# Four result buffers, the router's bias added once a layer, and rows staged by halves in a graph network with experts

## The chip, the core and the metric

The kernel runs on one core of a Trainium2 chip. Its time is the device time of one execution in microseconds. Before the change three runs took 1678.58, 1679.40 and 1682.12 us, median 1679.4. The five engines are TensorE (PE, its weight loads PEld), VectorE (DVE), ScalarE (ACT), GpSimd (POOL) and SyncE (SP, which issues transfers). Each has one instruction stream, and semaphores order them against each other.

## The reference

3125 nodes, 103,125 edges, 128 features in and out, 256 hidden, three layers, four weak and four strong experts, of which each node takes two.

```python
h = jnp.maximum(_layernorm(x), 0.0) @ W_in + b_in
for l in range(3):
    agg = segment_sum(h[src], dst) / deg
    logits = concatenate([h, agg]) @ router_W[l] + router_b[l]
    vals, idx = top_k(logits, 2)
    gates = softmax(vals)
    weak   = relu(agg @ weak_W[l] + weak_b[l])                     # 4 experts
    sh     = relu(agg @ strong_W1[l] + strong_b1[l])               # 4 experts, 512 wide
    strong = sh @ strong_W2[l] + strong_b2[l]
    moe = sum of gate * expert over the two chosen
    h = h + sigmoid(h @ conf_W[l] + conf_b[l]) * moe
out = x + (h @ W_out + b_out)
```

## The kernel before

Nodes lie in 25 blocks of 128 rows. The work comes in stages; a barrier (`join`) stands only at the end of a layer.

**Projection and graph.** Block by block PE transposes the normalised rows, projects them, transposes the projection and forms the part of the router's logits that comes from h (`logits_of_block`, L145). There the bias of the router is a third product: a row of ones (`ones_row`, L96) by the bias row. ScalarE keeps the logits in `h_logits` (L133). When its 25 blocks are done, VectorE makes the keys from which POOL and PE build the adjacency matrix, which goes to `at_scratch`.

**Phase A of a layer.** The adjacency comes back block by block (`load`, L1156, into `at_in_sb`, 800 KB a block). PE aggregates, VectorE chooses the two experts of each node (`choose`, `place`), and POOL scatters a copy of the aggregated row for each of the two into `slot_inputs`, sorted by expert, with the node's destination and its gate behind the 256 values.

**Phase B.** The sorted rows are taken in units of 256 (two halves of 128), each of one expert; a weak expert's units come first. Rows of four units are held in `x_rows` (in `phase_buffer`); SyncE loads a unit's rows (`rows`, L1203) when the unit four back is gated (`y_final`). Every operand of a product is split in a high and a low part, and three products are formed. Per unit, with s the half:

- ScalarE `stage_rows` (L1377) copies both halves of the unit two ahead into `x_now` (the tile `hT`), in one instruction, when both halves of the unit one ahead are transposed (`xT_done`).
- PE `transposes` (L1707, the products at L1710) turns half s of the unit one ahead; ScalarE `upper` (L1372) copies its high part out of PSUM, VectorE `lower` (L1565) subtracts the low part.
- PE multiplies: a weak unit has six products a half (L1724), a strong unit four groups of six into `unit_bank` (L1734), the activations of ScalarE (L1398, L1399) with VectorE's low part (L1599), then four groups of six (L1752).
- VectorE `result` (L1570) adds the expert's bias into `y_sb`, a ring of two units in the tile `stage`; ahead of it `sent` (L1590) waits until the scatter of the unit two back has landed (`y_out`). Then `gated` (L1575) copies the destinations and multiplies both halves by their gates, with a maximum for weak experts (L1585; strong L1587).
- POOL (L1286) scatters each half to `token_results` as it is gated. It takes units in pairs, so an odd number of units is filled up by one more.

The streams of the engines are written out by hand in program order; `hold` is a wait and a counter. At the stage's end SyncE starts the first two loads of adjacency for the next layer (`load_first`, L1225) and then waits for the last scatters.

**Phase C, the refresh.** SyncE fetches the first result of a block (L948), POOL adds the second by an accumulating transfer (L957), in four buffers; VectorE adds them to h (`combine`, L961) and makes the low part (L1624) after ScalarE's high part (L1418); PE transposes (L142) and forms the logits. After the third layer a last stage does the same with the output projection.

## Time and profile before

| | before |
|---|---|
| profiled execution | 1678.59 us, span 1677.0 |
| median of three runs | 1679.4 us |
| PE | 1334.7 us, 80% |
| PEld | 1053.6 us, 63% |
| DVE | 992.1 us, 59% |
| ACT | 869.1 us, 52% |
| POOL | 572.8 us, 34% |

The page's slices of the span, 42 us each (busy tenths; PEclk the granted clock in tenths):

```profile
PE   3998898995899935994889994579489998469836
DVE  6458899993466645563536664556345666456534
ACT  1247777774566613762466761346246675236501
PEclk9999999997999979996589997999559999699955
```

The layers can be told apart by ACT's and PEclk's pattern: from slice 10 phase A, from slice 14 phase B, around slice 19 the refresh with a clock of 5 to 6, and so again. The expert stages lie at about 611 to 764, 1036 to 1180 and 1440 to 1590 us. Timelines give the start of an instruction, its length, and in brackets how long its engine had been idle and what released it; a pair merged into one row has "x2". Register work and waits of a stream are not shown as busy and appear as "issue", or under the name of a semaphore checked last.

### The profile page before, as it was taken

What the parts mean: (1) busy time and instruction counts of PE and PEld (TensorE: products, weight loads), DVE (VectorE), ACT (ScalarE), POOL (GpSimd) and SP (SyncE); (2) the same over time, 40 slices, a digit from 0 to 9 for tenths busy, and PEclk for the clock granted to TensorE, in tenths of its full rate; (3) what the DMA queues carried; (4) which work ended last, traced back from release to release, by engine and by line L of the source; (5) the groups of instructions that cost most, each with busy time, mean ns of one, the idle gap of its engine ahead of it and who ended that gap; (6) DMA issues with size and microseconds to landing.
All of it is one profiled execution on the core that took longest, in us unless ns stands there. A gap on an engine that the chain in (4) does not pass through costs nothing. (4 is left out here: it accounts for less than half of the span.)

```text
span 1677.0 us, 43269 instructions
## 1 busy us (share of the span) xinstructions
PE 1334.7 (80%) x7959; PEld 1053.6 (63%) x7959; DVE 992.1 (59%) x4120; ACT 869.1 (52%) x1963; POOL 572.8 (34%) x675
## 2 busy tenths in 40 slices
PE   3998898995899935994889994579489998469836
PEld 2854444443677725994767773579477776359824
DVE  6458899993466645563536664556345666456534
ACT  1247777774566613762466761346246675236501
POOL 6324566301132224333312222543322223353322
PEclk9999999997999979996589997999559999699955
DMA  2005766776565424225446652432545553342255
GB/s 66 5 3 149 192 168 171 176 204 181 181 209 198 155 67 126 82 76 130 90 157 206 200 173 61 134 109 85 136 101 193 201 199 128 93 134 76 84 127 110
DMA packets 140458, 223.70 MB, mean 133 GB/s; under 512 B 32585, under 2 KB 107361, under 8 KB 140362
## 3 DMA queue, kind: packets, MB, share of 16 engines
q1 hardware_dynamic: 108378, 167.00, 34.2%
q0 software_dynamic: 31984, 55.64, 12.1%
q8 instruction: 33, 0.54, 0.1%
q14 instruction: 63, 0.52, 0.1%
HBM read 130.47 MB, written 94.08 MB: 134 GB/s over the span
## 5 line engine op out<-in xcount | busy, mean ns | idle before, releaser
L1683 PE MATMUL bank<-h_parts,shared 128*128 128x512 f32 x1875 | 485.7, 407 | 27.4 <-ACT shared L1311 27.4
L1683 PEld LDWEIGHTS bank<-h_parts,shared 128*128 128x128 f32 x1875 | 341.6, 191 | 91.3 <-issue 27.6
L1286 POOL DMA_INDIRECT token_results<-stage,dest x180 | 180.4, 1002 | 307.2 <-DVE stage L1587 143.4
L1267 POOL DMA_INDIRECT slot_inputs<-phase_buffer,slot_now x150 | 150.5, 1003 | 383.4 <-DVEq L1511 275.1
L1311 ACT ACTIVATE shared<-at_in_sb 128x640 fp32r<-128x640 f16 x375 | 242.6, 725 | 3.3 <-issue 1.6
L600 DVE TENSOR_SCALAR oh_m<-iota_m,key_m 128x400 f16<-128x400 f16 x980 | 234.9, 318 | 8.3 <-PE bank L701 6.5
L701 PE MATMUL bank<-oh_m,oh_s 128*128 128x400 f16 x980 | 199.7, 335 | 19.6 <-DVE oh_m L600 8.8
L1710 PE MATMUL bank<-identf,hT 128*128 128x128 f32 x360 | 69.3, 296 | 122.7 <-ACT hT L1381 67.0
L701 PEld LDWEIGHTS bank<-oh_m,oh_s 128*128 128x128 f16 x980 | 85.5, 97 | 112.4 <-issue 65.4
L495 ACT ACTIVATE oh_s<-bank 128x512 f16<-128x512 f32 x250 | 143.2, 597 | 2.6 <-PE bank L715 2.3
L142 PE MATMUL bank<-identf,h_new 128*128 128x128 f32 x200 | 66.3, 435 | 95.5 <-DVE h_new L972 84.9
L482 ACT ACTIVATE piece<-bank 128x400 f16<-128x400 f32 x196 | 99.2, 506 | 64.9 <-PE bank L701 51.3
L1572 DVE TENSOR_TENSOR stage<-bank,bias 128x256 f32 x174 | 71.2, 421 | 100.4 <-PE bank L1724 56.8
L1710 PEld LDWEIGHTS bank<-identf,hT 128*128 128x128 f32 x360 | 42.9, 149 | 133.2 <-issue 133.0
L430 POOL DMA_DIRECT2D ed<-in_edges x96 | 108.2, 1131 | 44.5 <-issue 44.5
L1734 PE MATMUL bank<-shared,w_hi 128*128 128x256 f32 x608 | 112.0, 287 | 6.7 <-DVE shared L1567 6.7
L1325 ACT ACTIVATE phase_buffer<-bank 128x256 f32<-128x256 f32 x75 | 28.9, 385 | 169.8 <-PE bank L1655 169.8
L1374 ACT ACTIVATE shared<-bank 128x256 fp32r<-128x256 f32 x180 | 64.8, 387 | 100.0 <-PE bank L1710 70.2
L1752 PE MATMUL bank<-w_hi,shared 128*128 128x256 f32 x608 | 112.6, 285 | 0.0
L1398 ACT ACTIVATE phase_buffer<-bank,b_sb 128x256 f32<-128x256 f32 x152 | 72.6, 478 | 68.7 <-PE bank L1734 68.0
L142 PEld LDWEIGHTS bank<-identf,h_new 128*128 128x128 f32 x200 | 35.6, 214 | 109.3 <-DVE h_new L972 89.9
L1381 ACT ACTIVATE hT<-phase_buffer 128x512 f32 (+1 forms) x93 | 58.7, 632 | 86.6 <-DMA phase_buffer<-slot_inputs 55.1
(198 smaller groups left out, 2567.9 us busy)
## 6 DMA issues: line engine op xcount, KB each, us to landing
at_in_sb<-at_scratch SPq DMA_DIRECT2D x75, 800.0 KB, 4.6
slot_inputs<-fill SPq DMA_DIRECT2D x24, 1161.0 KB, 9.3
phase_buffer<-slot_inputs SPq DMA_DIRECT2D x96, 258.0 KB, 2.8
at_scratch<-piece SPq DMA_DIRECT2D x25, 800.0 KB, 4.2
stage<-in_pieces SPq DMA_DIRECT2D x60, 256.0 KB
phase_buffer<-token_results SPq DMA_DIRECT2D x48, 128.0 KB, 2.4
phase_buffer<-token_results POOLq DMA_DIRECT2D x48, 128.0 KB, 3.2
y_got<-token_results SPq DMA_DIRECT2D x24, 128.0 KB, 2.4
```

What stands on the lines that cost most here:

```text
L142: last = nc.tensor.transpose(bank[6 + u][:, k * P:(k + 1) * P], h_new[:, u, k * P:(k + 1) * P], identf[:])
L430: pool.dma_start(ed[:, par, g * CH:(g + 1) * CH, :], edges[bass.ds(first, CAP), :].rearrange("(p k) two -> p k two", k=CH)).then_inc(ed_in ...
L495: nc.scalar.activation(oh_s[:, half, GRP * g:GRP * (g + 1)].rearrange("p c n -> p (c n)"), bank[6 + g % 2][:], ACT.Relu).then_inc(hot_s_re ...
L600: last = nc.vector.tensor_scalar(oh_m[:, gi % HOTS, c], iota_m[:], key_m[:, par, s:s + 1], None, ALU.is_equal)
L701: last = nc.tensor.matmul(bank[gi % 4][:, 0:MW], oh_s[:, half, gi * CH + c], oh_m[:, gi % HOTS, c], start=(c == 0), stop=(c == CH - 1))
L1267: nc.gpsimd.indirect_dma_start(out=slot_x[:], out_offset=bass.IndirectOffsetOnAxis(ap=slot_now[0:rows, v % 2, k:k + 1], axis=0), in_=agg_o ...
L1286: nc.gpsimd.indirect_dma_start(out=results[:], out_offset=bass.IndirectOffsetOnAxis(ap=dest[:, p, s:s + 1], axis=0), in_=y_sb[:, p, s], in ...
L1311: last = nc.scalar.activation(at_r[:, u].rearrange("p s d -> p (s d)")[:, cols], at[:, cols], ACT.Copy)
L1683: last = nc.tensor.matmul(bank[u][:, 0:2 * H], at_r[:, slot, s, :], h_parts[:, s].rearrange("p k f -> p (k f)"), start=(a + s == 0), stop= ...
L1710: last = nc.tensor.transpose(bank[x_bank[s]][:, k * P:(k + 1) * P], x_now[:, s, k * P:(k + 1) * P], identf[:])
L1734: last = nc.tensor.matmul(bank[unit_bank[f]][:, 0:TOK], w[:, NWEAK + KH * (e - NWEAK) + k, f * P:(f + 1) * P], a[:, k].rearrange("p s n -> ...
L1752: last = nc.tensor.matmul(bank[3 + s][:, 0:H], a[:, f, s * P:(s + 1) * P], w[:, q, cols], start=(f + j == 0), stop=(f == KF - 1 and j == 2))
```

## The change

Five things change together.

- `y_sb` becomes a ring of four units (`YRING`), laid over `at_in_sb`, which phase B doesn't use otherwise. VectorE waits by `ring_free` at the start of a unit for a count that POOL raises (`landed`), two units behind its scatters. POOL takes units in fours; missing ones are filled up with destinations out of bounds (`nowhere`, `pad`).
- The gates move from VectorE to ScalarE (`gate`), one activation with a scale per row for each half, at the end of a unit, behind the bias add of that half (`y_ready`).
- Rows are staged by halves, half s as soon as half s of the unit one ahead is transposed.
- The router's bias is loaded to all rows and added to `h_logits` by VectorE in one instruction at the start of phase A; the third product goes.
- `load_first` moves into phase C, behind the first four fetches and a wait for all scatters. The scatter of a layer's last block takes all 128 rows, the missing ones out of bounds.

```diff
@@ logits_of_block
-                nc.tensor.matmul(bank[4 + u][:, 0:NE1], hT[:, u, k, :],
-                                 route_sb[:, bass.ds(layer, 1), k, :].rearrange("p o e -> p (o e)"),
-                                 start=(k == 0), stop=False)
-            nc.tensor.matmul(bank[4 + u][:, 0:NE1], ones_row[:],
-                             route_b_sb[:, bass.ds(layer, 1)].rearrange("p o e -> p (o e)"), start=False, stop=True
-                             ).then_inc(hl_done, 1)
+                last = nc.tensor.matmul(bank[4 + u][:, 0:NE1], hT[:, u, k, :],
+                                        route_sb[:, bass.ds(layer, 1), k, :].rearrange("p o e -> p (o e)"),
+                                        start=(k == 0), stop=(k == KH - 1))
+            last.then_inc(hl_done, 1)
...
@@ tiles
-            y_sb = stage_f[:].rearrange("p (u s f) -> p u s f", u=2, s=2)
+            y_sb = at_in_sb[:].rearrange("p u s d -> p (u s d)")[:, 0:4 * YRING * H].bitcast(F32).rearrange(
+                "p (u s f) -> p u s f", u=YRING, s=2)
...
@@ SyncE
+                def phase_c(l):
+                    for v in range(GOT):
+                        fetch_block(sp, y_got, l, v, v, P)
+                    every_quad_sent()
+                    load_first(l + 1)
+                    with sp.Fori(1, (NB - 1) // GOT) as i:
+                        for v in range(GOT):
+                            fetch_block(sp, y_got, l, GOT * i + v, v, P)
+                    fetch_block(sp, y_got, l, NB - 1, 0, LROWS)
...
@@ GpSimd, phase B
-                    with pool.Fori(0, pairs) as i:
-                        for p in range(2):
+                    def landed(q, quads_so_far):
+
+                        hold(pool, y_out[q], 32 * quads_so_far + 16)
+                        pool.sem_inc(y_free, 1)
+
+                    with pool.Fori(0, quads) as i:
+                        for q in range(YRING):
+                            U = YRING * i + q
+                            landed((q + 2) % YRING, quads_before + i + q // 2)
                             for s in range(2):
...
+                    landed(2, quads_before + quads)
...
@@ ScalarE, phase B
+                    def gate(e, G, U, s):
+
+                        hold(act, y_ready, 2 * G + s + 3)
+                        y = y_sb[:, bass.ds(U % YRING, 1), s].rearrange("p o f -> p (o f)")
+                        scale = x_rows[:, bass.ds(U % RING, 1), s, H + 1:H + 2].rearrange("p o f -> p (o f)")
+                        nc.scalar.activation(y, y, ACT.Relu if e < NWEAK else ACT.Copy, scale=scale).then_inc(y_final, 1)
 
                     def unit(e, G, S, U):
                         X = G + l
                         if e < NWEAK:
                             for s in range(2):
+                                stage_rows(X + 2, U + 2, s)
                                 hold(act, y_done, 2 * G + s + 1)
                                 upper(X + 1, s)
-                                if s == 0:
-                                    stage_rows(X + 2, U + 2)
+                            for s in range(2):
+                                gate(e, G, U, s)
                             return
...
                         for s in range(2):
                             upper(X + 1, s)
-                        stage_rows(X + 2, U + 2)
+                        for s in range(2):
+                            stage_rows(X + 2, U + 2, s)
+                        for s in range(2):
+                            gate(e, G, U, s)
...
@@ VectorE, phases A and B
+                    hold(dve, hl_kept, NB * (l + 1) + 2)
+                    nc.vector.tensor_tensor(h_logits[:], h_logits[:],
+                                            route_b_sb[:, bass.ds(l, 1)].to_broadcast([P, NB, NE1]), ALU.add)
...
                     def unit(e, G, S, U):
                         X = G + l
+                        ring_free(U)
+                        nc.vector.tensor_copy(
+                            dest_of(U), x_rows[:, bass.ds(U % RING, 1), :, H:H + 1].rearrange("p o s f -> p (o s f)"))
...
-                        sent(U)
                         for s in range(2):
                             result(e, G, U, s)
                             if e < NWEAK:
                                 lower(X + 1, s)
-                        gated(e, U)
```

Below, line numbers of the changed kernel are some 30 to 40 higher. ScalarE's stream in the loop of a weak expert before (`shared` is the high part, `hT` the staged rows):

```order
L107 ISA [waits y_done]
L1374 ACTIVATE shared<-bank 128x2x128 [waits xT_done]
L107 ISA
L107 ISA [waits x_in20]
L107 ISA [waits x_in21]
L1381 ISA [waits xT_done]
L1381 ACTIVATE hT<-phase_buffer 128x512
L107 REGISTER_ALU
L107 REGISTER_ALU [waits y_done]
L1374 ACTIVATE shared<-bank 128x2x128 [waits xT_done]
```

and now:

```order
L106 ISA [waits x_in20]
L106 ISA [waits x_in21]
L1420 ISA [waits xT_done]
L1420 ACTIVATE hT<-phase_buffer 128x256
...
L1412 ACTIVATE shared<-bank 128x2x128 [waits xT_done]
...
L1420 ISA [waits xT_done]
L1420 ACTIVATE hT<-phase_buffer 128x256
...
L1412 ACTIVATE shared<-bank 128x2x128 [waits xT_done]
...
L1428 ISA [waits y_ready2]
...
L1428 ACTIVATE at_in_sb<-at_in_sb,phase_buffer 128x256
...
L1428 ISA [waits y_ready2]
L1428 ACTIVATE at_in_sb<-at_in_sb,phase_buffer 128x256
```

The one staging of 512 values between the copies is now two of 256, each ahead of a copy, and two gates (L1428, waiting for `y_ready2`, the bias add) stand behind the second copy. ScalarE's stream at the end of a strong unit and the start of the next before:

```order
L107 ISA [waits x_in20]
L107 ISA [waits x_in21]
L1381 ISA [waits xT_done]
L1381 ACTIVATE hT<-phase_buffer 128x512
...
L1117 COMPARE_AND_BRANCH
...
L1398 ACTIVATE phase_buffer<-bank,b_sb 128x256 [waits unit_done,lo_ready]
L1399 ACTIVATE shared<-bank,b_sb 128x256
```

and now:

```order
L106 ISA [waits x_in20]
L106 ISA [waits x_in21]
...
L1420 ACTIVATE hT<-phase_buffer 128x256
...
L1420 ISA [waits xT_done]
L1420 ACTIVATE hT<-phase_buffer 128x256
...
L1428 ISA [waits y_ready2]
...
L1428 ACTIVATE at_in_sb<-at_in_sb,phase_buffer 128x256
...
L1428 ISA [waits y_ready2]
L1428 ACTIVATE at_in_sb<-at_in_sb,phase_buffer 128x256
...
L1125 COMPARE_AND_BRANCH
...
L1445 ACTIVATE phase_buffer<-bank,b_sb 128x256 [waits unit_done,lo_ready]
L1446 ACTIVATE shared<-bank,b_sb 128x256
```

The gates stand between the last staging of a unit and the first activation (L1445) of the next. SyncE's stream from phase B to phase C before:

```order
L1158 DMA at_in_sb<-at_scratch 128x3200 [waits at_used0]
...
L1158 DMA at_in_sb<-at_scratch 128x3200 [waits at_used1]
...
L107 ISA [waits x_in20]
L107 ISA [waits y_out0,x_in21]
L107 ISA [waits y_out1]
L107 ISA [waits xT_done]
L934 UNCONDITIONAL_BRANCH [waits x_staged]
...
L948 ISA [waits combined]
L948 DMA phase_buffer<-token_results 128x256
```

and now:

```order
L106 ISA [waits x_in20,x_in21]
L106 ISA [waits y_out0]
L106 ISA [waits y_out1]
L106 ISA [waits y_out2]
L106 ISA [waits y_out3]
...
L106 ISA [waits x_staged]
...
L945 DMA phase_buffer<-token_results 128x256
...
L945 ISA [waits combined]
L945 DMA phase_buffer<-token_results 128x256
...
L1176 COMPARE_AND_BRANCH [waits y_out1,y_out2,y_out3]
...
L1166 DMA at_in_sb<-at_scratch 128x3200 [waits at_used0]
...
L1166 DMA at_in_sb<-at_scratch 128x3200 [waits at_used1]
```

The two adjacency loads have moved from ahead of the first fetch of results to behind the fourth, and behind waits for three more scatter counts.

## Rows read from the trace of the kernel before

**Rows 1.** Stretches, layer one, weak and strong part: length, busy us (count), clock, DMA.
```profile
611.00:670.00 59.00, 35.29 (x230) 31.21 (x231) 31.31 (x100) 20.36 (x46) 25.55 (x26) 0.88 0.40 117
670.00:763.00 93.00, 92.59 (x780) 92.12 (x779) 57.85 (x163) 63.74 (x165) 31.03 (x30) 0.98 0.28 83
```

**Rows 2.** The gates by line: ns min/median/max, first and last start.
```profile
L1585 DVE TENSOR_SCALAR stage<-stage,phase_buffer x38: 346/352/355, 1043.2 to 1112.7; - x38
...
L1587 DVE TENSOR_SCALAR stage<-stage,phase_buffer x30: 345/352/355, 678.5 to 763.8; - x30
```

**Rows 3.** Timeline, one weak unit: start us, length, engine, line, idle before.
```profile
636.82 0.41 DVE L1567 TENSOR_TENSOR shared<-bank,shared 128x256 fp32r<-128x256 f32 x1
...
637.30 0.98 POOL L1286 DMA_INDIRECT token_results<-stage,dest  x1 [0.30 <-issue]
...
637.67 0.41 PE L1710 MATMUL bank<-identf,hT 128*128 128x128 f32 x2 [1.58 <-DVE shared L1567]
...
638.59 0.28 PE L1724 MATMUL bank<-w_hi,shared 128*128 128x256 f32 x1
...
639.17 0.39 ACT L1374 ACTIVATE shared<-bank 128x256 fp32r<-128x256 f32 x1 [1.89 <-PE bank L1710]
...
640.09 0.63 ACT L1381 ACTIVATE hT<-phase_buffer 128x512 f32 x1 [0.53 <-issue]
...
640.59 0.43 DVE L1572 TENSOR_TENSOR stage<-bank,bias 128x256 f32 x1 [1.70 <-PE bank L1724]
```

**Rows 4.** Timeline, one strong unit.
```profile
695.68 0.28 PE L1752 MATMUL bank<-w_lo,shared 128*128 128x256 f32 x1
...
696.81 0.47 ACT L1398 ACTIVATE phase_buffer<-bank,b_sb 128x256 f32<-128x256 f32 x1 [1.72 <-PE bank L1734]
...
697.18 0.47 ACT L1399 ACTIVATE shared<-bank,b_sb 128x256 fp32r<-128x256 f32 x1
...
697.92 0.43 DVE L1599 TENSOR_TENSOR shared<-phase_buffer,shared 128x256 fp32r<-128x256 f32 x1 [0.24 <-ACT shared L1399]
...
699.47 0.48 ACT L1399 ACTIVATE shared<-bank,b_sb 128x256 fp32r<-128x256 f32 x1
...
700.10 0.43 DVE L1599 TENSOR_TENSOR shared<-phase_buffer,shared 128x256 fp32r<-128x256 f32 x1 [0.31 <-ACT shared L1399]
...
700.77 0.40 PE L1752 MATMUL bank<-w_hi,shared 128*128 128x256 f32 x2
...
701.71 0.28 PE L1752 MATMUL bank<-w_lo,shared 128*128 128x256 f32 x1
```

**Rows 5.** Page, group L1398; then the line L1207, issue to landing.
```profile
L1398 ACT ACTIVATE phase_buffer<-bank,b_sb 128x256 f32<-128x256 f32 x152 | 72.6, 478 | 68.7 <-PE bank L1734 68.0
...
DMA to landing us min/median/max: 2.6/2.8/3.3
```

**Rows 6.** Timeline, input projection.
```profile
39.44 6.99 DVE L122 CAST h_parts<-h_new 128x256 fp32r<-128x256 f32 x1
...
74.32 0.59 PE L152 MATMUL bank<-route_b_sb,ones_row 1*128 1x9 f32 x2
...
74.85 0.47 PE L670 MATMUL bank<-identf,x_all 128*128 128x128 f32 x1
...
101.53 0.70 POOL L416 CAST key_k<-src_k 128x40 f32<-128x40 int32 x4 [35.27 <-DVEq L589]
```

**Rows 7.** Waits of VectorE, first refresh: total us, times, longest.
```profile
DVE h_parts L1624 <- ACT h_parts L1418: 2.8, 9, 0.8
```

**Rows 8.** Timeline, end of layer one; then the line L1158, issue to landing.
```profile
766.05 0.98 POOL L1286 DMA_INDIRECT token_results<-stage,dest  x1 [0.30 <-issue]
...
773.65 7.54 SPq L948 DMA_DIRECT2D phase_buffer<-token_results  x5
...
776.66 3.70 POOL L957 DMA_DIRECT2D phase_buffer<-token_results  x4 [5.43 <-DMA phase_buffer<-token_results]
...
DMA to landing us min/median/max: 4.1/4.6/8.2
```

More of the change, by code:

```diff
@@ L1110, in pairs_of, with quads_of @@
                 return total, eng.snap(pairs, min_val=NE // 2, max_val=UNITS // 2 + 2)
+            def quads_of(eng, total):
+                return eng.snap(nc.s_assert_within((total + YRING - 1) // YRING, NE // YRING, UNITS // YRING + 1,
+                                                   skip_runtime_bounds_check_because="an expert has at least one unit"),
+                                min_val=NE // YRING, max_val=UNITS // YRING + 1)
             def each_expert(eng, unit, before, counts, last=None):
@@ L1407, in phase_b @@
                     counts = counts_of(act, l)
-                    stage_rows(before[0] + l, 0)
+                    for s in range(2):
+                        stage_rows(before[0] + l, 0, s)
                     for s in range(2):
                         upper(before[0] + l, s)
-                    stage_rows(before[0] + l + 1, 1)
-                    each_expert(act, unit, before, counts)
+                    for s in range(2):
+                        stage_rows(before[0] + l + 1, 1, s)
+                    each_expert(act, unit, before, counts, pad)
                 def phase_c(l):
@@ L1557, in phase_a @@
                     dve.drain()
-                    nc.vector.tensor_scalar(halves[:], halves[:], 1, None, ALU.logical_shift_right)
+                    for k in range(2):
+                        nc.vector.tensor_scalar(halves[:, k:k + 1], halves[:, k:k + 1], k + 1, None, ALU.logical_shift_right)
                     dve.drain()
@@ L1614, in phase_b @@
                         lower(before[0] + l, s)
-                    each_expert(dve, unit, before, counts, sent)
-                    dve.drain()
-                    dve.sem_inc(y_final, 2)
+                    each_expert(dve, unit, before, counts, pad)
                 def phase_c(l):
```

128 lines of the change are left out of this document (70 added, 58 removed).

## The prediction

> **What bounds the kernel now.** I read the page first, for the share of each engine and the 40 slices: PE is 80% busy, but in blocks with holes between them, so one engine's total says little and the stages have to be taken one by one. Three kinds of stage are touched by the change: the input projection at the start, the expert stages (29 units a layer: 49 weak and 38 strong units over the three layers), and the two refresh stages between layers.
>
> The expert stage of layer one splits in two [rows 1]. In its weak part PE works 35.29 us of 59; in its strong part 92.59 us of 93 at a granted clock of 0.98. So weak units wait for something and strong units are PE's own time. The spacing of units comes from the gate instructions, two a unit: 19 weak units of layer two between 1043.2 and the last pair at 1112.4, (1112.4 - 1043.2)/18 = 3.84 us a unit; 15 strong units between 678.5 and some 763.5, 85.0/14 = 6.07 us [rows 2].
>
> Then the timeline of one weak unit [rows 3]. PE's last product of half 0 starts at 638.59 and ends at 638.87; ScalarE copies the next half at once, at 639.17. VectorE, though idle, adds the bias only at 640.59, 1.72 us after the product. In between stands the wait `sent` for the scatter of two units back, whose second half was issued at 637.30. So the ring of two result buffers paces the weak units: bias add, two gates, POOL, landing, next bias add into the same buffer, 3.84 x 2 = 7.7 us for two units. Last the timeline of one strong unit [rows 4]: PE's last product of one unit starts at 695.68 (ends 695.96), that of the next at 701.71 (ends 701.99), 6.03 us apart, with PE never idle.
>
> **Weak units: what is late next.** With four buffers the landing has four units of time and drops out. Three loops remain.
>
> The data loop of a half, from rows 3: product end to ScalarE's copy 0.30 (638.87 to 639.17), the copy 0.39, hand-over to VectorE 0.15 (taken from 699.47 + 0.48 to 700.10 in rows 4), subtraction 0.41, hand-over to PE 0.44 (636.82 + 0.41 = 637.23 to 637.67), transposes and products to the start of the last one 0.92 (637.67 to 638.59), its length 0.28. Sum 2.89 us.
>
> ScalarE's queue: it now carries six operations a unit (two stagings by halves, two copies, two gates) where it carried three, and each of them has waits of its own ahead. From a copy with three waits and a computed address to its start took 0.92 us (639.17 to 640.09); from that to the next copy 0.54, of which 0.63 - 0.09 was the long copy itself, so a short one with one or two waits is 0.35 to 0.45. After the last gate come the loop's branch and the three waits of a staging: 0.92 + 0.2 = 1.1. Then 0.45, 0.35, 0.35, 0.45 to the first gate and 0.4 to the second: 3.1 us. The second gate moreover waits for the bias add of half 1, 0.1 more. The third loop: the load of a unit's rows starts only when the unit four back is gated: gate 0.48 [rows 5], about 0.5 to SyncE's issue, 2.8 (2.6 to 3.3) to the landing [rows 5], then staging, copies and gates of a unit, some 2.7; 6.5 for two units, 3.2 a unit. Loops of 2.9, 3.2 and 3.2 that share engines don't mesh perfectly; I take 3.3 us. POOL needs two scatters of 0.98 + 0.30 [rows 3], 2.6, and stays below.
>
> Gain: (3.84 - 3.3) x 46 (49 units, the first of each layer has no interval) = 25 us. Bounds: 2.89 us a unit would be 44 us; six operations at 0.54 and 0.6 for the extra waits are 3.84, no gain.
>
> ScalarE as the place of the gate: the bias activations, which have one operand per row as a gate has, take 478 ns [rows 5], VectorE's gates 352 ns [rows 2]. The Trainium skill speaks against the move (ScalarE: Activation LUTs, Rules for kernel authors): maximum and multiplication belong on VectorE. By that rule alone each of 174 gates would lose the difference, 0.13 us, 22 us in all; by the rows the weak unit has VectorE's wait to give back, and the length is hidden there. It agrees with the trace on the strong unit below, where nothing hides it.
>
> **Strong units: the new wait.** ScalarE's gates stand at the unit's end and wait for the bias add, which waits for PE's last product. Behind them in the same queue stands the first activation of the next unit, which PE's second matrix product needs. Let T be the end of PE's last product, 695.96. Before, that first activation started at 696.81, T + 0.85. Now: bias add of half 1 at T + 0.25 (a hand-over as above), 0.42 long; second gate 0.28 later, T + 0.95; loop branch, wait, next activation 0.5 on (as between two operations above), T + 1.45. From the first activation to the end of VectorE's fourth subtraction is 700.10 + 0.43 - 696.81 = 3.72; VectorE no longer does gates ahead of the first (697.92, an eighth of a microsecond after it could), so 3.6. The fourth subtraction feeds products that start at 700.77, 0.24 after it, of which 0.15 is the hand-over: the slack is 0.1. From there to the unit's end 1.22. Sum 1.45 + 3.6 + 0.15 + 1.22 = 6.42, against 6.03: +0.39 us x 35 = +13.5 us. Bounds: 0 if gate and branch fit under PE's first product group, and 1.0 x 35 = 35 us if the gates reach T + 2.
>
> **The projection at the start.** The one-row product of the bias stands between the logits and the next transposition, PE has no idle there: 74.32 to 74.85, 0.53 us a block [rows 6]. VectorE stands still from 39.44 for 6.99 us, which four blocks' worth of PE work can't help, and two of the 25 bias products come after VectorE's last block; 19 count: 19 x 0.53 = 10 us. It is on the path: POOL has waited 35.27 us for the keys that VectorE makes after its last block [rows 6]. Bounds 0 and 25 x 0.53 = 13. The one added addition a layer on VectorE and the padded last scatter are 0.3 us each, hidden or weighed out by the staging by halves.
>
> **The refresh stages.** The same bias product goes, 25 a stage, but VectorE sets the pace; what it gets back is its wait for ScalarE's copy, which queues behind the logits: 2.8 us [rows 7]. Two stages: 5.6 us. Bounds: 0, and 0.53 x 50 = 27 if PE set the pace all the time; I stay at the row of the wait.
>
> **The ends of the expert stages.** 29 units leave three empty turns of a ring of four, before one of two. So POOL issues six empty scatters where it issued two, 4 x 1.28 = 5.1 us more. Between layers POOL's first add waited until 776.66 for SyncE's first fetch (773.65), which waited for the empty scatter [rows 8]; now the fetch no longer waits, POOL does: from 766.05 + 0.98, 0.9 of hand-over and 7.7 of empty scatters to 775.7, 1 us earlier. Against it, the two loads of adjacency (800 KB, 4.6 us each, up to 8.2 [rows 8]) now stand in SyncE's queue ahead of the fifth fetch, where they stood ahead of the first: +3 by half of their 9.2 us, less 1. Twice +2 = +4 (0 to +12). At the last layer's end the whole 5.1 counts: +5.
>
> **Sum.** -25 + 13.5 - 10 - 5.6 + 4 + 5 = -18 us. The profiled execution took 1678.6 us (span 1677.0 and 1.6 around it), the runs' median is 1679.4, 0.8 above. Forecast 1660 us.
>
> **The rivals.**
> - The gates don't delay the strong units (chance 0.15). For it: VectorE is freed of them, and the activations come in a chain with waits of its own. Against it: the slack of 0.1 us. Time 1660 - 13.5 = 1646.
> - The weak units come only to 3.6 us, held by SyncE's loads or by ScalarE's waits (0.2). For it: six queued operations; against it: the sums above. Gain 11 instead of 25: 1674.
> - Slower: ScalarE's queue is as long as the ring was, weak units stay at 3.8, or the ring still paces them since POOL waits for the landing two units back before it issues (0.12). For it: the upper bound of 3.84. Against it: short copies overlap by 0.09, and POOL's two scatters leave 1.2 us. Then the strong units' 13.5 and the ends' 9 stand against 15.6: 1686. It decides at a weak unit of 3.7 us: (3.84 - 3.7) x 46 = 6.4 us just pays the rest.
> - TensorE's clock in the strong part (0.03). Rows 1 show 0.98 granted where PE is never idle and 0.88 where it idles two fifths. If 0.4 us of idle a unit let it fall to 1.2 GHz for a tenth of the strong part, 38 x 6 x 0.1 = 23 us: 1683. The Trainium skill (TensorE: Matmul & The Clock Gate, Part 1) says that throttled is the default and that activity releases it; a unit 94% busy should keep it, and the trace agrees.
>
> **How the numbers follow.** Forecast 0.5, with its own range 1648 to 1670; rivals as above. Eight in ten: 1640 to 1680, which takes in the hidden gates and the weak loop at 3.6. A measurement tells no change from about 0.2%, 3.4 us: faster is under 1676. Of the forecast 0.48, of the first rival all, of the second 0.15 lie there: 0.78; within 0.2% 0.08; slower 0.14.
>
> **What would show it.** Weak: spacing of gates 3.3 us, no bias add waiting for a scatter, ScalarE about 70% busy where units run. Strong: spacing 6.4, PE idle 0.3 to 0.4 a unit before the second product's groups, released by VectorE's subtraction, ScalarE's first activation 1.45 us after PE's last product. Start: VectorE's last projection block some 10 us earlier. Ends: six empty scatters, first fetch 4 us earlier, fifth fetch late. The forecast is wrong if weak units stay above 3.6 or strong ones reach 6.8.

## The result and the profile after

The changed kernel takes 1632.1 us (median of four runs, 1629.0 to 1632.9), the kernel before 1679.0. The ratio is 0.972, interval 0.970 to 0.974: 47 us faster, where 18 were forecast, and under the forecast's range, which began at 1640. Run once more beside other kernels it took 1627.5 us (ratio 0.971, 0.966 to 0.975). The profiled execution of after took 1629.0 us, span 1627.4, so the two spans differ by 49.6 us.

The page of after, its engines, its slices of 41 us each, and the groups of the new gate, of VectorE's low part and of the bias add (busy, mean ns, idle before and its releaser):

```profile
PE 1278.7 (79%) x7809; PEld 995.6 (61%) x7809; DVE 948.7 (58%) x3965; ACT 960.1 (59%) x2230; POOL 575.9 (35%) x686
...
PE   3798988993999847993599994697479997579636
...
L1428 ACT ACTIVATE at_in_sb<-at_in_sb,phase_buffer x174 | 87.9, 509 | 38.2 <-DVE at_in_sb L1636 32.4
L1654 DVE TENSOR_TENSOR shared<-phase_buffer,shared 128x256 fp32r<-128x256 f32 x152 | 64.7, 426 | 73.3 <-ACT shared L1446 73.3
L1636 DVE TENSOR_TENSOR at_in_sb<-bank,bias 128x256 f32 x174 | 73.5, 422 | 53.9 <-PE bank L1782 34.7
```

ScalarE carries the gates, 87.9 us, and waits for VectorE's bias add ahead of them; VectorE in turn waits 73.3 us for ScalarE's activations. No wait for a scatter is left in front of the bias add. The weak and the strong part of layer one, answering to [rows 1] in the same columns, again for after:

```profile
580.00:638.00 58.00, 38.65 (x280) 34.88 (x281) 27.62 (x80) 39.61 (x102) 27.46 (x28) 0.94 0.44 127
640.00:729.00 89.00, 88.01 (x713) 84.39 (x711) 48.12 (x124) 72.99 (x194) 27.34 (x28) 1.00 0.29 79
```

In 58 us of the weak part PE starts 280 products where it started 230 in 59: weak units are faster. In the strong part it starts 713 in 89 us, 8.0 a microsecond, where it started 780 in 93, 8.4: strong units are slower.

Where the 49.6 us lie, from the timelines of the two profiled executions, in us:

| stretch | forecast | measured |
|---|---|---|
| to the last addition of the projection (98.98, now 72.95) | -10 | -26.0 |
| end of an aggregation to the first transposition of phase B (23.2, 23.3, 22.0; now 17.4, 17.1, 17.0) | 0 | -17.0 |
| phases B, first to last weak or strong product | -11.5 | -11.4 |
| end of a phase B to the first addition to h, three times | +9 | +8.6 |
| two refresh stages | -5.6 | -3.5 |

Together -49.3. Phases B and the ends came out in the size forecast. Two stretches, 33 us together, make the miss: the start, and the passage from phase A to phase B.

**The start.** PE in the projection of after: start, length, line, shape; x2 is a merged pair.

```profile
52.28 0.86 PE L148 MATMUL bank<-route_sb,hT 128*128 128x9 f32 x4
53.00 0.45 PE L667 MATMUL bank<-identf,x_all 128*128 128x128 f32 x1
53.24 1.06 PE L675 MATMUL bank<-w_in_sb,h 128*128 128x256 f32 x2
54.10 0.45 PE L141 MATMUL bank<-identf,h_new 128*128 128x128 f32 x2
54.38 0.51 PE L148 MATMUL bank<-route_sb,hT 128*128 128x9 f32 x4
54.75 0.31 PE L667 MATMUL bank<-identf,x_all 128*128 128x128 f32 x1
54.89 0.60 PE L675 MATMUL bank<-w_in_sb,h 128*128 128x256 f32 x2
```

At 54.1 the same products become nearly twice as fast: the pair at L675 takes 1.06 us, then 0.60. A block took 2.24 us and takes 1.16 to 1.22 from there on. Before, each block took 2.86 us, but for the one at VectorE's long cast and the last two; two blocks of before by their pairs of L678:

```profile
72.25 1.06 PE L678 MATMUL bank<-w_in_sb,h 128*128 128x256 f32 x2
...
75.11 1.06 PE L678 MATMUL bank<-w_in_sb,h 128*128 128x256 f32 x2
```

So PE left the lower of its two clocks in the middle of the stage, which before it never did. The records of the granted clock agree: the first one in the trace of after, of 1.00, stands at 54.2 us, and the first one of before, of 1.00 as well, only at 116.7, behind the stage. Ahead of its first record a profile shows 1.00 too, though the products there have the length of the lower clock; up to there the lengths are the witness.

**The passage.** POOL's last two scatters of phase A, layer one, in the kernel before, and the load that waits for them; then the same of after:

```profile
599.24 1.61 POOL L1267 DMA_INDIRECT slot_inputs<-phase_buffer,slot_now  x1 [3.12 <-issue]
...
601.15 1.56 POOL L1267 DMA_INDIRECT slot_inputs<-phase_buffer,slot_now  x1 [0.30 <-issue]
...
607.84 5.24 SPq L1207 DMA_DIRECT2D phase_buffer<-slot_inputs  x4
```

```profile
572.88 0.98 POOL L1295 DMA_INDIRECT slot_inputs<-phase_buffer,slot_now  x1 [2.88 <-DVEq L1574]
...
574.17 0.98 POOL L1295 DMA_INDIRECT slot_inputs<-phase_buffer,slot_now  x1 [0.30 <-issue]
...
577.00 5.21 SPq L1222 DMA_DIRECT2D phase_buffer<-slot_inputs  x4
```

From the second scatter to the load it was 6.7 us and is 2.8. The scatters of 53 rows moreover took 1.6 us of POOL's time each, where all others take 0.98.

### The profile page after: what moved, and what is told of

The parts are those of the page before. It is cut to its first block and busy times, and to the rows that moved or that the text cites. A ratio compares the mean times of both kernels' runs of the same rounds, so it can differ in the third digit from the quotient of the medians.

```text
span 1627.4 us, 43910 instructions
## 1 busy us (share of the span) xinstructions
PE 1278.7 (79%) x7809; PEld 995.6 (61%) x7809; DVE 948.7 (58%) x3965; ACT 960.1 (59%) x2230; POOL 575.9 (35%) x686
## 5 line engine op out<-in xcount | busy, mean ns | idle before, releaser
L1322 POOL DMA_INDIRECT token_results<-at_in_sb,dest x192 | 187.6, 977 | 288.4 <-ACT at_in_sb L1428 256.1
L1295 POOL DMA_INDIRECT slot_inputs<-phase_buffer,slot_now x150 | 146.9, 980 | 381.9 <-DVEq L1574 269.1
L141 PE MATMUL bank<-identf,h_new 128*128 128x128 f32 x200 | 62.7, 413 | 127.5 <-DVE h_new L969 114.2
L1420 ACT ACTIVATE hT<-phase_buffer 128x256 f32 (+1 forms) x186 | 72.4, 411 | 89.8 <-PE bank L1768 42.4
L1810 PE MATMUL bank<-w_hi,shared 128*128 128x256 f32 x608 | 117.7, 292 | 1.7
L141 PEld LDWEIGHTS bank<-identf,h_new 128*128 128x128 f32 x200 | 32.1, 200 | 140.0 <-DVE h_new L969 120.0
L1428 ACT ACTIVATE at_in_sb<-at_in_sb,phase_buffer x174 | 87.9, 509 | 38.2 <-DVE at_in_sb L1636 32.4
L1654 DVE TENSOR_TENSOR shared<-phase_buffer,shared 128x256 fp32r<-128x256 f32 x152 | 64.7, 426 | 73.3 <-ACT shared L1446 73.3
L1636 DVE TENSOR_TENSOR at_in_sb<-bank,bias 128x256 f32 x174 | 73.5, 422 | 53.9 <-PE bank L1782 34.7
```

What stands on the lines that cost most here:

```text
L1295: nc.gpsimd.indirect_dma_start(out=slot_x[:], out_offset=bass.IndirectOffsetOnAxis(ap=slot_now[:, v % 2, k:k + 1], axis=0), in_=agg_out[:, ...
L1322: nc.gpsimd.indirect_dma_start(out=results[:], out_offset=bass.IndirectOffsetOnAxis(ap=dest[:, q, s:s + 1], axis=0), in_=y_sb[:, q, s], in ...
L1810: last = nc.tensor.matmul(bank[3 + s][:, 0:H], a[:, f, s * P:(s + 1) * P], w[:, q, cols], start=(f + j == 0), stop=(f == KF - 1 and j == 2))
```

## The experiments

Every kernel ran against the kernel before on the same chip. Columns: median of the runs and ratio with its interval; then from the profiled execution, in us: start of the last product of `logits_of_block` in the projection (the third one, where there is one); from the last scatter of phase A to the first transposition, sum of three layers; first transposition to last bias add, sum of the three phases B; spacing of the first halves' bias adds, mean of 46 weak and of 35 strong units; from the last bias add of layer three to the end.

| kernel | us | ratio | proj. | passage | B | weak | strong | end |
|---|---|---|---|---|---|---|---|---|
| before | 1679.0 | | 103.5 | 32.9 | 436.3 | 3.90 | 6.09 | 91.0 |
| after | 1632.1 | 0.972 (0.970-0.974) | 75.0 | 19.4 | 424.4 | 3.44 | 6.45 | 96.2 |
| after, again | 1627.5 | 0.971 (0.966-0.975) | 76.1 | 19.8 | 426.3 | 3.43 | 6.47 | 96.2 |
| e1 bias once | 1647.1 | 0.980 (0.978-0.983) | 87.5 | 33.1 | 433.9 | | | 90.4 |
| e2 bias of 128 rows | 1675.9 | 0.999 (0.997-1.000) | 99.4 | 32.6 | 437.7 | | | 90.9 |
| p1 long third product | 1656.7 | 0.986 (0.984-0.987) | 80.5 | 33.2 | 435.5 | | | 90.8 |
| e3 last scatter 128 | 1669.0 | 0.993 (0.990-0.996) | 103.6 | 21.0 | 434.4 | | | 95.2 |
| e4 and last in the loop | 1664.6 | 0.993 (0.990-0.995) | 103.9 | 20.8 | 432.8 | | | 95.2 |
| g1 = e1 + e3 | 1639.3 | 0.977 (0.975-0.979) | 74.8 | 20.6 | 435.2 | 3.95 | 6.06 | 95.2 |
| f1 strong gates on VectorE | 1636.1 | 0.974 (0.971-0.976) | 80.4 | 19.7 | 425.4 | 3.44 | 6.44 | 97.5 |
| f2 all gates on VectorE | 1639.0 | 0.976 (0.973-0.980) | 78.6 | 20.6 | 428.0 | 3.57 | 6.37 | 96.5 |
| f3 staging in one | 1633.1 | 0.972 (0.968-0.976) | 78.7 | 20.4 | 421.7 | 3.29 | 6.50 | 96.2 |
| f6 after, late copy | 1636.3 | 0.975 (0.971-0.980) | 75.8 | 19.5 | 428.2 | 3.41 | 6.58 | 96.8 |
| f5 = f1 + late copy | 1622.4 | 0.965 (0.962-0.969) | 76.9 | 19.5 | 408.2 | 3.41 | 6.04 | 96.8 |
| f7 = f5 + f3 | 1612.6 | 0.960 (0.959-0.962) | 75.8 | 20.6 | 405.6 | 3.26 | 6.03 | 96.8 |

### What made the projection 26 us shorter

**e1**, before with only the bias taken out of PE:

```diff
-            nc.tensor.matmul(bank[4 + u][:, 0:NE1], ones_row[:],
-                             route_b_sb[:, bass.ds(layer, 1)]..., start=False, stop=True)
+ (phase A, VectorE)  h_logits += route_b_sb of the layer, on all rows
```

> Before, with only the router's bias taken out of PE (two products for the logits, one addition on VectorE at the start of each phase A). Theory A (the one-row product keeps PE at the slow of its two speeds in the projection, where its absence brings block spacing from 2.86 to about 1.2 us late in the stage): last projection addition 26 us earlier, 25 single products of 0.53 us cannot explain that; the refresh stages give 3.5 us more; whole run about 29 us faster, 1650. Theory B (only the product's own time counts, and the rest of the 26 us came from another part of the change): projection 10 to 13 us earlier, whole run 14 to 17 us faster, 1663 to 1666.

Measured 1647.1 us, 32 less (theory A said 29). Its profiled execution was by chance its slowest, 1658.6 us, and tells more than the others would. Three windows of e1 (columns as in [rows 1], PE alone):

```profile
60.00:70.00 10.00, 10.00 (x42) 0.50 0.10 7
70.00:80.00 10.00, 10.00 (x43) 0.50 0.01 2
80.00:90.00 10.00, 7.33 (x45) 0.84 0.00 0
```

In this execution the records of the clock begin at 35.2 us, and they say it outright: 0.50, that is 1.2 GHz, and then in 80 to 90 the step up to 2.4 GHz. PE was busy 10 of 10 us in every window at the lower clock. By the spacing of its blocks this execution had been fast from 35.4 to 38, stood still under VectorE's long cast, was slow from 47.5 (2.24 us a block) and fast again only from 83. In the other kernels without a short third product the last rise came at 54 to 67 us. So the moment of the rise varies, and it alone moves the end of the projection by up to 12 us: e1 and g1 (below) have the same projection, and it ended at 87.5 and 74.8. The other four runs of e1 were at 1643 to 1647 with a mean granted clock of 0.877 to 0.881 against 0.866 here.

**e2**, the bias product kept, but with 128 rows:

```diff
-        ones_row = sb("ones_row", [1, P], F32)      # 1.0
+        ones_row = sb("ones_row", [P, P], F32)      # 1.0 / P, bias on all rows
```

> Before, with the bias product still there, but over all 128 rows (the row of ones is a 128x128 tile of 1/128, the bias loaded to all rows), so PE has as many products as before and as long ones, and none of one row. If the single row is what keeps PE slow in the projection: block spacing falls from 2.86 to under 1.5 us late in the stage, and the last projection addition comes 20 to 25 us earlier, near the kernel without the product. If it is the third product's presence or its wait, whatever its rows: no change from before, 1679. If only its own time counts: no change either; the two are told apart by the kernel without the product.

Measured no change (0.999). All blocks but the one at the long cast took 2.67 us, and PE stayed slow to the end. The single row costs 0.2 us a block itself and is not what holds the clock down. **p1**, the bias once a layer and a useless third product of 128 columns in its place:

```diff
+            last = nc.tensor.matmul(bank[4 + u][:, P:2 * P], hT[:, u, 0, :], identf[:], start=True, stop=True)
```

> Before, with the bias once a layer, and a third product back in the bias product's place: a useless one of 128 columns (the transposed block by the identity, into columns that nobody reads). The short third product, of one row or of 128, kept PE at its slow speed through all the projection (block spacing 2.86 and 2.67 us), without it PE became fast at 35 to 83 us. If it is a third product or its place that keeps PE slow: block spacing about 2.6 us to the end, projection's end near 100, run 1679 or more. If it is that the product is a short one (9 columns), a long one does not hinder the change: PE becomes fast within the stage, and the projection ends before 90, run 1645 to 1660.

Measured 1656.7 us, as the theory of the short product said. PE of p1, one slow block and one fast:

```profile
53.14 0.86 PE L148 MATMUL bank<-route_sb,hT 128*128 128x9 f32 x4
53.86 0.77 PE L151 MATMUL bank<-identf,hT 128*128 128x128 f32 x2
54.42 0.42 PE L668 MATMUL bank<-identf,x_all 128*128 128x128 f32 x1
54.64 1.06 PE L676 MATMUL bank<-w_in_sb,h 128*128 128x256 f32 x2
...
76.85 0.51 PE L148 MATMUL bank<-route_sb,hT 128*128 128x9 f32 x4
77.21 0.47 PE L151 MATMUL bank<-identf,hT 128*128 128x128 f32 x2
77.52 0.60 PE L676 MATMUL bank<-w_in_sb,h 128*128 128x256 f32 x2
```

It has as many products as before, and a slow block is nearly as long (2.77 against 2.86 us), yet PE becomes fast at 58, and blocks then take 1.43 us. So it is not a third product as such that holds PE at the lower clock, but this short one of nine columns. How the chip decides was not tried, nor was the length of p1's product parted from its standing outside the sum of the logits. The Trainium skill (TensorE: Matmul & The Clock Gate, Part 1) says that activity releases the lower clock. The traces of p1 and after agree, where PE rose in the middle of its work at 58 and 54 us. Those of before and e2 do not: PE, which the profile shows busy in 10.00 of 10 us, stayed at the lower clock to the end of the projection. There the measurement decides.

### What made the passage to phase B 17 us shorter

**e3**, before with only the padded last scatter, still behind its loop, and **e4**, the same as the last of the loop:

```diff
-                    scatter(NB - 1, 0, LROWS)
+                    scatter(NB - 1, 0)              # rows 53 to 127 out of bounds
```

```diff
+                    scatter(0, 0)
                     with pool.Fori(0, (NB - 1) // AGG) as i:
-                        for v in range(AGG):
-                            scatter(AGG * i + v, v)
-                    scatter(NB - 1, 0)
+                        for k in range(AGG):
+                            scatter(AGG * i + 1 + k, (1 + k) % AGG)
```

> Before, with only the scatter of a layer's last block taken over all 128 rows, the missing 75 out of bounds; it still stands behind the loop. Before, the 53-row scatters take 1.56 to 1.61 us where others take 0.98, and SyncE's load of the sorted rows is issued 6.7 us after the second one's start; after the whole change it is 2.8 us. Theory A (a scatter of 53 rows lands later than one of 128): issue of the load 2.8 us after the second scatter, phase A to first transposition 4 to 5 us shorter a layer, 12 to 15 us in all, 1665. Theory B (staging by halves or the order of loops did it): same as before, 1679.

> As the last one, and the last block's scatter is moreover the last of the loop (the first block's stands ahead of the loop instead). Before, POOL starts the first of the last two scatters 2.35 us after VectorE's destinations are there, after the whole change 1.0 us. If code behind the loop costs that: 1.3 us a layer more than with the 128 rows alone, 4 us in all, and the stretch from phase A's last aggregation to the first transposition comes to 17.2 to 17.5 us. If not, the two kernels are the same.

The passage fell from 32.9 to 21.0 us in e3, the lower end of theory A's 12 to 15. In layer one, the second scatter and the load that waits for it:

```profile
599.13 0.98 POOL L1267 DMA_INDIRECT slot_inputs<-phase_buffer,slot_now  x1 [0.30 <-issue]
601.89 1.26 SPq L1207 DMA_DIRECT2D phase_buffer<-slot_inputs  x2
```

The order of the loop did nothing more in the passage (20.8), so e4's expectation of a further cost of code behind the loop was a miss: in e3 as well POOL starts 1.1 us after VectorE's destinations, where it took 2.35 with 53 rows. Measured from the end of the aggregation, as in the table of stretches, e3 gives 14.7 of the 17.0 us. Staging by halves can have little part in it: with the staging in one again (f3, below) the passage takes 20.4 us, with halves 19.4. The transfers of a stretch around the two last scatters, of before (598 to 608 us) and of e3 (597 to 605.5 us), in GB/s by fortieths and in packets:

```profile
GB/s 0 0 0 0 0 0 0 0 0 0 0 0 0 17 22 20 20 17 0 0 17 35 37 53 35 38 1 17 0 0 33 33 17 33 17 4 0 0 0 0
...
q0 software_dynamic: 480, 0.12, 6.9%
```

```profile
GB/s 0 0 0 0 0 0 0 0 0 0 0 156 103 0 0 0 0 156 103 0 0 0 0 0 0 0 0 19 68 112 170 335 359 272 199 262 306 253 121 34
...
q0 software_dynamic: 96, 0.11, 3.8%
```

The same 0.12 MB went in 480 packets that trickled over nearly 6 us, mostly at 17 to 53 GB/s; padded, it goes in 96 packets, in two bursts at over 100 GB/s. What follows in e3 from the 28th fortieth on is the load of the rows. Their time was 6.9% of 16 engines over 10 us, 11 us of one engine, within 5.6: two engines at work, for two scatters. Padded it is 3.8% of 16 over 8.5 us, 5.2 us within four slices of 0.21: six engines. The Trainium skill (DMA: Bandwidth & Descriptors, Why a DMA increments its semaphore by 16 and not by 1) has the rule: a transfer is split over the largest number of engines up to 16 that divides its rows. For 53, a prime, that is one engine; for 128 it is 16. The trace agrees for 53 rows, with about one engine for each scatter. For 128 it shows more engines, six in the mean of the bursts, and no run here shows the sixteen.

e3 as a whole gained 10 us, less than in the passage alone, since its last stage takes 4.2 us longer (95.2 for 91.0). In e3 SyncE begins that stage 10.6 us after the start of POOL's last empty scatter, in before 6.3 and in after 6.6, and the stage is as long in e4 and g1 as in e3 (95.2). Why is open; the work in between was not changed.

**g1**, the two edits together and nothing else.

> Before, with just two small edits: the bias once a layer and the last scatter over 128 rows. Ring of two, gates on VectorE, staging as before. If the two effects are independent: 1679 less 32 (bias alone) less 10 (scatter alone) = 1637, only 5 us above the whole change, so that four buffers, gates on ScalarE and staging by halves together are worth 5 us. If the padded scatter and the staging by halves only work together, or the projection's gain needs the rest: 1645 or more.

Measured 1639.3 us, near the 1637 of two effects that don't depend on each other. Two edits of a few lines, made in the change by the way, are worth 40 of the 47 us. The four buffers, the gates on ScalarE and the staging by halves give the other 7: phases B 11 us shorter (435.2 to 424.4), part of it paid back at the ends. These three parts of the change were only tried on top of the two small ones.

### The strong units

**f1**, after with strong gates on VectorE; **f6**, after with the wait for the ring and the copy of destinations behind VectorE's six subtractions; **f5**, both.

```diff
@@ f1, ScalarE, strong unit
-                        for s in range(2):
-                            gate(e, G, U, s)
@@ f1, VectorE, strong unit, behind both results
+                        for s in range(2):
+                            nc.vector.tensor_scalar(y, y, gate, None, ALU.mult).then_inc(y_final, 1)
@@ f6, VectorE, start of a unit
-                        ring_free(U)
-                        nc.vector.tensor_copy(dest_of(U), x_rows[...])
@@ f6, VectorE, behind lower(X + 1, s)
+                        ring_free(U)
+                        nc.vector.tensor_copy(dest_of(U), x_rows[...])
```

> After, with the gates of strong units back on VectorE, behind both bias adds; ScalarE keeps the gates of weak units. Theory of the prediction (ScalarE's gate stands ahead of the next unit's first activation): spacing of strong units falls from 6.4 to 6.05 us, first activation again 0.85 us behind PE's last product, 35 x 0.37 = 13 us less, 1619. Rival (the time went elsewhere: PE's own products, the ring's wait or the copy of destinations on VectorE): spacing stays at 6.4, 1632. A third way: VectorE's gates delay its first subtraction of the next unit by more than before: 6.2, 1625.

> After, gates on ScalarE as in it, with the wait for the ring and the copy of destinations behind VectorE's six subtractions. If ScalarE's first activation (1.4 us behind PE's last product) sets the strong unit, as predicted: spacing stays 6.4 to 6.5, phase B 424 to 426, 1630. If the copy was the cause all along: 6.1, phase B 413, 1618.

> After with the gates of strong units on VectorE, and now the wait for the ring and the copy of destinations too stand behind VectorE's six subtractions instead of ahead of them. With the gates alone on VectorE, its first subtraction of a strong unit came 2.23 us after PE's last product (before: 1.96), behind that copy, and PE stopped at the fourth one's products; spacing 6.28. Theory (the copy and its wait are the rest of the loss): first subtraction at 1.96, spacing 6.05, phase B of the three layers 425.4 to 417 us. Rival (PE's stop comes from its own queue at the unit's branch): spacing stays 6.28 and phase B 425.

Alone, neither helped (6.44 and 6.58, after 6.45); together they give 6.04, a little less than before the change (6.09). f1's expectation of 6.05 was a miss; f6's of no gain held, though it came out 4 us slower than after. f5's of 6.05 held as well; its gain in phases B, 17 us for the 8 expected, is larger because the expectation took f1's spacing from one unit at 6.28. One strong unit of after, then of f1, of f6 and of f5; the last product of a unit comes first in each:

```profile
663.93 0.28 PE L1810 MATMUL bank<-w_lo,shared 128*128 128x256 f32 x1
...
664.53 1.11 ACT L1428 ACTIVATE at_in_sb<-at_in_sb,phase_buffer  x2 [0.80 <-DVE at_in_sb L1636]
665.46 0.17 DVE L1649 CAST dest<-phase_buffer  x1 [0.57 <-issue]
665.73 0.47 ACT L1445 ACTIVATE phase_buffer<-bank,b_sb 128x256 f32<-128x256 f32 x1
666.72 0.42 DVE L1654 TENSOR_TENSOR shared<-phase_buffer,shared 128x256 fp32r<-128x256 f32 x1 [1.09 <-ACT shared L1446]
667.45 0.42 DVE L1654 TENSOR_TENSOR shared<-phase_buffer,shared 128x256 fp32r<-128x256 f32 x1 [0.31 <-ACT shared L1446]
667.60 0.28 PE L1810 MATMUL bank<-w_lo,shared 128*128 128x256 f32 x1
668.02 0.47 PE L1810 MATMUL bank<-w_hi,shared 128*128 128x256 f32 x2
```

```profile
666.61 0.28 PE L1822 MATMUL bank<-w_lo,shared 128*128 128x256 f32 x1
...
667.81 0.48 ACT L1445 ACTIVATE phase_buffer<-bank,b_sb 128x256 f32<-128x256 f32 x1 [1.73 <-PE bank L1804]
668.87 0.17 DVE L1659 CAST dest<-phase_buffer  x1 [0.51 <-issue]
669.12 0.84 DVE L1664 TENSOR_TENSOR shared<-phase_buffer,shared 128x256 fp32r<-128x256 f32 x2
```

```profile
666.07 0.28 PE L1810 MATMUL bank<-w_lo,shared 128*128 128x256 f32 x1
...
667.95 0.47 ACT L1445 ACTIVATE phase_buffer<-bank,b_sb 128x256 f32<-128x256 f32 x1
...
668.94 0.43 DVE L1651 TENSOR_TENSOR shared<-phase_buffer,shared 128x256 fp32r<-128x256 f32 x1 [1.91 <-ACT shared L1446]
```

```profile
663.86 0.28 PE L1822 MATMUL bank<-w_lo,shared 128*128 128x256 f32 x1
...
664.96 0.47 ACT L1445 ACTIVATE phase_buffer<-bank,b_sb 128x256 f32<-128x256 f32 x1 [1.47 <-PE bank L1804]
665.95 0.42 DVE L1661 TENSOR_TENSOR shared<-phase_buffer,shared 128x256 fp32r<-128x256 f32 x1 [0.33 <-ACT shared L1446]
```

With T the end of that product (its start and 0.28), the first activation comes at T + 1.52 in after (665.73 - 664.21), at 0.92 in f1, 1.60 in f6 and 0.82 in f5. The first subtraction comes at T + 2.51, 2.23, 2.59 and 1.81; before it was 1.96 [rows 4]. In f1 ScalarE is early again, but VectorE first does two gates, then 0.51 us of branch and wait, then the copy, and is late all the same. What PE's second product group waits for is the fourth subtraction. In the mean of 35 units it ends at T + 4.50 in before, 5.02 in after, 4.99 in f1, 5.11 in f6 and 4.43 in f5: each cure alone leaves it half a microsecond late. PE then stops at the products of the low part: in after from 667.60 on, where the second subtraction ends at 667.87 and the next product starts at 668.02. After each stop its first product takes 0.19 us to the next start instead of 0.12.

### The weak units and the best version

**f2**, after with all gates on VectorE (f1, and the weak gates too), and **f3**, after with the two stagings of a unit in one instruction again:

```diff
-                                stage_rows(X + 2, U + 2, s)
                                 hold(act, y_done, 2 * G + s + 1)
                                 upper(X + 1, s)
+                                if s == 0: stage_rows(X + 2, U + 2)    # both halves, 128x512
```

> The changed kernel itself, once more, as the foot of the three beside it: 1632 us by every theory. Its projection can tell something by itself: the kernel before with the bias product removed came from 1658.6 down to 1643 in five runs, and in its profiled run PE changed to its fast speed at 35, lost it in VectorE's stall and found it again only at 83. If that moment is chance, the projection here ends at another time than 72.95 us.

> After, with all gates back on VectorE; ring of four, staging by halves and the rest stay. Tells whether the weak units gained from the ring alone or from ScalarE's gates too. Theory A (the ring is what counts, queue of VectorE: two bias adds, two subtractions, two gates, one copy and a drain, some 3.2 us): weak spacing 3.3 to 3.4 as after, strong 6.05, 1619. Theory B (VectorE then gates before it can subtract the next half, which PE waits for): weak spacing 3.6 to 3.8, 10 to 19 us more than with strong gates alone moved, 1629 to 1638.

> After, with the rows of a unit staged in one instruction as before (in a weak unit behind the first copy). If staging by halves gives the weak units their pace: weak spacing rises from 3.4 to 3.6 or more, 9 us or more slower, 1641. If the ring and the gates give it: the same within 4 us, 1632; one long copy of 0.63 us costs less of ScalarE's queue than two of 0.41, so even 3 us faster is possible. The stretch between phase A and the first transposition grows by 0.2 us a layer in both cases.

The unchanged kernel's projection ended at 76.1 for 75.0: PE's rise came 3 us later there. Gates on VectorE cost the weak units 0.13 us each (3.57 for 3.44): neither theory A (3.3 to 3.4) nor B (3.6 to 3.8), and nearer B, as the time of 1639.0 is. Even so the ring, with the staging by halves in it, brought most of the way from 3.90. Staging by halves was a loss in the weak units: in one instruction the unit takes 3.29, and phases B are 2.7 us shorter than in after. The run as a whole does not show it (1633.1): in its profiled execution PE rose at 66 instead of 54, and the projection ended 3.7 us later.

**f7**, f5 and f3 together:

> All that helped, together: strong gates on VectorE, copy of destinations late, and staging in one instruction (which made phase B of the three layers 421.7 us against 424.4 to 426.2 in the changed kernel). Expected: strong units 6.05, weak ones as with whole staging, 421.7 - 38 x 0.35 = 408 us for the three phases B, run about 1619. Rival: staging in one instruction helped only because ScalarE's queue was full of gates, and gains nothing more here: 413, 1624. The moment at which PE becomes fast in the projection moves every one of these by some us.

Measured 1612.6 us, ratio 0.960 (0.959 to 0.962), 20 us below the changed kernel. Weak units 3.26, strong 6.03, phases B 405.6, even less than the first theory's 408. Phases B give 2.6 of the 10 us below f5. The rest shows in stages that f3's edit doesn't touch, 3.4 us of it between the projection and the first aggregation; over all kernels here, with the same code there, that stretch took from 309.6 to 314.4 us. So differences of a few us between two of these kernels are read from the stage concerned, and not from the run.

## Why the prediction was wrong

- **Projection, mis-sized: 10 us forecast, 26 measured.** The term "19 x 0.53 = 10 us" took the product's own time only, and that a little low: a slow block went from 2.86 to 2.24 us, by 0.62. The runs showed that the product also held PE at 1.2 GHz: in eleven profiled executions without it PE rose within the stage, for good at 54 to 83 us, and a block then took 1.16 to 1.22 us (1.43 with p1's long third product). In four with it (as it was or with 128 rows) it did not; their first records of the full clock stand at 112 to 117 us, behind the stage. The prediction read the granted clock of two stretches of phase B alone and weighed the clock as a danger of the strong part, not as a gain at the start.
- **The padded last scatter, the failed step: "0.3 us each, hidden or weighed out by the staging by halves".** It was priced at next to nothing without a row. The runs showed 12 us from the last scatter on (e3), and 14.7 of the 17.0 us with POOL's shorter and earlier scatters. The 53 rows' 1.6 us on POOL and SyncE's 6.7 us from the second scatter to the load stand in the trace of before, in a stretch from which the prediction took no row.
- **Weak units: right in kind, a little too good.** Spacing 3.44 for 3.3, by bias adds a gain of 0.46 for 0.54 a unit. No wait for a scatter is left. But the staging by halves, which the prediction counted on ScalarE's side only as two short copies, cost 0.15 us a unit.
- **Strong units: right size, incomplete cause.** 0.36 us for 0.39, first activation at T + 1.52 for T + 1.45 (1.42 in the mean of 35 units). But f1 showed a second cause of the same size, VectorE's copy and ring wait ahead of the subtractions, which the prediction passed over; either one hides the other.
- **ScalarE as the place of gates.** A gate takes 509 ns there, where the prediction went by the 478 of the bias activations, against 352 on VectorE. The rule of the Trainium skill cited there (ScalarE: Activation LUTs, Rules for kernel authors) holds for the strong units, f5 being 14 us faster than f6, and not for the weak, where f2 is slower than f1 (3.57 for 3.44 us a unit); all gates on VectorE with the late copy was not tried.
- **The ends, +8.6 for +9: the size right, one of its terms by luck; the refresh, -3.5 for -5.6, a little less.** After the last layer six empty scatters, 1.28 us each, stand in POOL's queue, and the stretch to the end is 5.2 us longer, as forecast. Between layers, SyncE's first fetch comes 4 us and POOL's first add 1 us earlier after PE's last product (7.0 for 11.0, 13.0 for 14.0), also as forecast. But the first addition to h comes 1.7 us later (19.1 for 17.4), since POOL's first four adds take 6.0 to 8.0 us to land where they took 3.3 to 4.5. The two loads of adjacency are issued right then; whether they are the cause was not tried. The forecast had their price at the fifth fetch, and there nothing is added: the fifth addition is 1.4 us late.
- **The rivals.** None of them had a gain of over 33 us, and none named the start or the passage. The strong units held the upper clock, against the last rival: 1.00 granted where PE was busy in 88.01 of 89 us. The range reached down only by what the expert stages could give; the bound of the projection's term was set at the product's own 13 us, though PE's pairs at L678 took 1.06 us there in before, a length that only after's 0.60 shows to be that of the lower clock.

## What to carry to other kernels

A transfer by index over a number of rows like 53 can go out on one engine: pad it to 128 rows with destinations out of bounds. Before counting a removed product at its own length, compare the lengths of equal products in different stages: where they are twice as long, the engine is at its lower clock, and a short product may be what keeps it there. And when an engine is relieved at the head of a chain of two, look at what the other has queued ahead of its link; here each queue alone hid the other's cure.

## What was not expected of the hardware

- PE busy in 10 of 10 us and yet at 1.2 GHz over the whole projection, 65 us, with a third short product a block; with a long one or none it rises, at a moment that varies between executions (from 54 to 67 us, once 83) and moves the end of the stage by as much as 12 us.
- A scatter of 53 rows costs POOL 1.6 us instead of 0.98, is cut into five times as many packets (480 for 96, of two scatters), and the load that waits for it starts 4 us later than behind one of 128.
- PE resumes after a stop with 0.19 us to its second product, where a running chain has 0.12. The first product behind the transpositions has 0.20 without a stop.
